# Biases of the first row stage added to x by GpSimd, its FFN weights loaded during the first attention, q and k projections as pairs of 64-column products

### Which function is being tuned?

```python
x = x + attn0(layernorm(x))   # scores multiplied by a decay mask per head, softmax, @ Wo.T + bo
x = x + ffn0(layernorm(x))    # xq, wq: FP6 values in blocks of 32 with a scale; xq @ wq.T + bias
x = x + attn1(layernorm(x))   # attn1(u) = layernorm(u + softmax(q k / 8) v @ Wo.T + bo) * gamma + beta
x = x + ffn1(layernorm(x))    # FP4 values in blocks of 16; silu(gate) * up, down projection
```

### What does the change do?

`rows0` loads both bias rows broadcast over 128 partitions. GpSimd adds the first to each x tile as it arrives, and the second after ScalarE has read the tile for its normalisation; the products of ones and bias rows are gone. The transposed loads of the FFN weights go to the end of SyncE's queue in the first attention, once the mask buffer that they overlay has been read for the last time (after head pair 7 of 8 has been masked). In both attentions each product of the q, k projections with 128 weight columns becomes two with 64 columns, on the two halves of the array's columns, with the same 512 moving columns. Semaphores are shared between stages, which changes no order.

```diff
@@ heads, layer 0
+    if layer == 0:
+        emask = [sb(f"emask{i}", [128, 2 * 4096], F16) for i in range(2)]
...
             for hp in range(NHP):
                 load_emask(sp, hp)
+            prep.sync_end(sp)
+            sp.wait_ge(mk, 64 * (NHP - 1))
+            for c in range(NC):
+                sp.dma_start(out=cm.wf[:, c * D:(c + 1) * D], in_=prep.units[0][1].ap()[:, c * 128:(c + 1) * 128],
+                             transpose=True).then_inc(cm.wf_in, 16)
@@ heads, both layers, qk_project
-            inst = pe.matmul(pqk(i)[:], wqk[hp % 2][:, j * D + c * 128:j * D + c * 128 + 128],
-                             u_fm[:, c * T + ts * 512:c * T + (ts + 1) * 512], start=(c == 0), stop=(c == NC - 1))
+            w0, u = j * D + c * 128, u_fm[:, c * T + ts * 512:c * T + (ts + 1) * 512]
+            pe.matmul(pqk(i)[0:64, :], wqk[hp % 2][:, w0:w0 + 64], u, start=(c == 0), stop=(c == NC - 1),
+                      tile_position=(0, 0))
+            inst = pe.matmul(pqk(i)[64:128, :], wqk[hp % 2][:, w0 + 64:w0 + 128], u, start=(c == 0), stop=(c == NC - 1),
+                             tile_position=(0, 64))
@@ rows0, SyncE
-        for t in range(3):
-            load(t)
-        for c in range(NC):
-            sp.dma_start(out=wf[:, c * D:(c + 1) * D], in_=stg.ap()[:, c * 128:(c + 1) * 128],
-                         transpose=True).then_inc(wf_in, 16)
+        load(0)
+        sp.dma_start(out=bob[:], in_=dA["bo_row"].ap().broadcast_to([128, D])).then_inc(bo_in, 16)
+        load(1)
+        sp.dma_start(out=fbb[:], in_=fb_d.ap().broadcast_to([128, D])).then_inc(fb_in, 16)
+        load(2)
         sp.dma_start(out=bvb[:], in_=dC["bv_row"].ap().broadcast_to([128, D])).then_inc(bv_in, 16)
@@ rows0, GpSimd
-        g.dma_start(out=cm.bo[0][:], in_=dA["bo_row"].ap()).then_inc(row_in, 16)
-        g.dma_start(out=fbr[:], in_=fb_d.ap()).then_inc(row_in, 16)
-        g.dma_start(out=cm.bo[1][:], in_=dC["bo_row"].ap()).then_inc(row_in, 16)
+        def out_bias(t):
+            g.wait_ge(x_in[t % 4], 16 * (t // 4 + 1))
+            g.tensor_tensor(xt[t % 4][:], xt[t % 4][:], bob[:], ALU.add).then_inc(xo, 1)
+        def ffn_bias(t):
+            g.wait_ge(ua, t + 1)
+            g.tensor_tensor(xt[t % 4][:], xt[t % 4][:], fbb[:], ALU.add).then_inc(xf, 1)
...
+        g.dma_start(out=cm.bo[:], in_=dC["bo_row"].ap()).then_inc(cm.bo_in, 16)
+        g.wait_ge(bo_in, 16)
+        out_bias(0)
+        out_bias(1)
+        g.wait_ge(fb_in, 16)
+        for t in range(NT):
+            ffn_bias(t)
+            if t + 2 < NT:
+                out_bias(t + 2)
@@ rows0, VectorE
-                v.wait_ge(x_in[t % 4], 16 * (t // 4 + 1))
+                v.wait_ge(xo, t + 1)
                 v.wait_ge(om, t + 1)
                 v.tensor_add(xt[t % 4][:], po[:], xt[t % 4][:]).then_inc(oa, 1)
...
-                v.wait_ge(ua, k + 1)
+                v.wait_ge(xf, k + 1)
                 v.tensor_add(xt[k % 4][:], pf[:], xt[k % 4][:]).then_inc(fa, 1)
@@ rows0, TensorE
-                pe.wait_ge(row_in, 48)
...
-            inst = pe.matmul(po[:, fsl], ones[0:1, :], cm.bo[0][0:1, fsl], start=False, stop=True)
...
-                    inst = pe.matmul(pf[:, fsl], ones[0:1, :], fbr[0:1, fsl], start=False, stop=True)
```

More of the change, by code:

```diff
@@ L65, in __init__ @@
         self.lst = sp("lst", [128, NT * 16], F32)
-        self.bo = [sp(f"bo{i}", [1, D], BF16) for i in range(2)]
+        self.bo = sp("bo", [1, D], BF16)
         sp.at = SB_LOW + 8192
@@ L72, in __init__ @@
         self.rest = sp.at
+        self.wf = Space(nc, "c_", self.rest)("wf", [128, NC * D], BF16)
+        self.bo_in = nc.alloc_semaphore("bo_row_in")
+        self.wf_in = nc.alloc_semaphore("first_ffn_weight_in")
         self.wo_at = SB_END - NC * D * 2
@@ L76, in __init__, with layer_norm_stats @@
         self.eye_d = nc.inline_tensor(np.eye(128, dtype=BFNP), name="eye_bf")
-        self.qk_in = [[nc.alloc_semaphore(f"qk_weights_in{n}{i}") for i in range(2)] for n in range(2)]
+        self.qk_in = [nc.alloc_semaphore(f"qk_weights_in{i}") for i in range(2)]
+        self.bn = Tally(nc, "half_statistics")
         self.wo_in = [nc.alloc_semaphore(f"wo_in{i}") for i in range(2)]
         self.w_loaded = nc.alloc_semaphore("ffn_weights_in")
-def layer_norm_stats(v, x, lst, c, bn, nbn, mean_var):
+def layer_norm_stats(v, x, lst, c, bn, mean_var):
     for i in range(2):
-        v.bn_stats(lst[:, c + 6 * i:c + 6 * i + 6], x[:, i * 512:(i + 1) * 512]).then_inc(bn, 1)
-    v.wait_ge(bn, nbn)
+        v.bn_stats(lst[:, c + 6 * i:c + 6 * i + 6], x[:, i * 512:(i + 1) * 512]).then_inc(bn.sem, bn.up())
+    v.wait_ge(bn.sem, bn.n)
     v.bn_aggr(lst[:, c + 12:c + 14], lst[:, c:c + 12]).then_inc(mean_var, 1)
@@ L358, in heads @@
         msk = [sb(f"msk{i}", [128, 1024], F32) for i in range(NM)]
-        emask = [sb(f"emask{i}", [128, 2 * 4096], F16) for i in range(2)]
         dm = sb("dm", [16, 8], F32)
@@ L379, in heads @@
     c_in = sem("consts_in")
-    w_in = cm.qk_in[layer]
+    w_in = cm.qk_in
     qk, qe = sem("qk_projected"), sem("qk_copied")
@@ L386, in heads @@
         x_in = [sem(f"x_in{i}") for i in range(4)]
-        bn, mv_s, ln_s, rstd_s, u_s = sem("bn"), sem("mean_var"), sem("ln_var"), sem("rstd"), sem("u_written")
+        mv_s, ln_s, rstd_s, u_s = sem("mean_var"), sem("ln_var"), sem("rstd"), sem("u_written")
         tr, cp = sem("transposed"), sem("u_fm_copied")
@@ L481, in stats @@
                 v.wait_ge(u_s, t - 1)
-            layer_norm_stats(v, xt[t % 4], lst, (t % 2) * 16, bn, 2 * t + 2, mv_s)
+            layer_norm_stats(v, xt[t % 4], lst, (t % 2) * 16, cm.bn, mv_s)
         def normalise(t):
@@ L673, in qk_project @@
                 if i % 8 == 0:
-                    pe.wait_ge(w_in[hp % 2], 32 * (hp // 2 + 1))
+                    pe.wait_ge(w_in[hp % 2], 32 * (layer * NHP // 2 + hp // 2 + 1))
                 if i >= 8:
@@ L756, in rows0 @@
     attn, u_fm, v_all, eye, ones, wo = cm.attn, cm.u_fm, cm.v_all, cm.eye, cm.ones, cm.wo[0]
-    wf, wv = sb("wf", [128, NC * D], BF16), sb("wv", [128, NC * D], BF16)
-    bvb = sb("bvb", [128, D], F32)
-    fbr = sb("fbr", [1, D], BF16)
+    sb.at += 2 * NC * D
+    wf, wv = cm.wf, sb("wv", [128, NC * D], BF16)
+    bvb, bob, fbb = sb("bvb", [128, D], F32), sb("bob", [128, D], F32), sb("fbb", [128, D], F32)
     lsta = sb("lsta", [128, 2 * 16], F32)
@@ L769, in rows0 @@
     pxq, pu = ps("pxq", [128, 1024], BF16), ps("pu", [128, 1024], BF16)
-    wf_in, wv_in, row_in, bv_in = sem("wf_in"), sem("wv_in"), sem("rows_in"), sem("bv_in")
+    wv_in, bv_in, bo_in, fb_in = sem("wv_in"), sem("bv_in"), sem("bo_in"), sem("fb_in")
+    xo, xf = sem("x_out_bias"), sem("x_ffn_bias")
     x_in, st = [sem(f"x_in{i}") for i in range(4)], [sem(f"stored{i}") for i in range(4)]
-    om, oa, bna, mva, rsa, ua = sem("projected"), sem("added"), sem("bn"), sem("mean_var"), sem("rstd"), sem("u")
+    om, oa, mva, rsa, ua = sem("projected"), sem("added"), sem("mean_var"), sem("rstd"), sem("u")
     q, tq, cq = Tally(nc, "r0_quant"), sem("xq_transposed"), sem("xq_copied")
     xq = sem("quantised")
-    fm, fa, bnb, mvb, rsb, ubs = sem("ffn"), sem("ffn_added"), sem("bn1"), sem("mean_var1"), sem("rstd1"), sem("u1")
+    fm, fa, mvb, rsb, ubs = sem("ffn"), sem("ffn_added"), sem("mean_var1"), sem("rstd1"), sem("u1")
     tu, cu, vm, vc = sem("u1_transposed"), sem("u1_copied"), sem("v_projected"), sem("v_copied")
@@ L811, in gpsimd_r0 @@
                             in_=src.ap().rearrange("(c p) f -> p c f", p=128)
-                            [:, :, hp * 128:(hp + 1) * 128]).then_inc(cm.qk_in[1][hp], 16)
+                            [:, :, hp * 128:(hp + 1) * 128]).then_inc(cm.qk_in[hp], 16)
+        g.dma_start(out=cm.bo[:], in_=dC["bo_row"].ap()).then_inc(cm.bo_in, 16)
[7 more added lines that the diff above has]
+                out_bias(t + 2)
     def vector_r0(v):
@@ L843, in vector_r0 @@
                     v.wait_ge(ua, t - 1)
-                layer_norm_stats(v, xt[t % 4], lsta, (t % 2) * 16, bna, 2 * t + 2, mva)
+                layer_norm_stats(v, xt[t % 4], lsta, (t % 2) * 16, cm.bn, mva)
             if 3 <= t:
@@ L854, in vector_r0 @@
                 v.wait_ge(fm, k + 1)
-                v.wait_ge(ua, k + 1)
+                v.wait_ge(xf, k + 1)
                 v.tensor_add(xt[k % 4][:], pf[:], xt[k % 4][:]).then_inc(fa, 1)
                 v.wait_ge(fa, k + 1)
-                layer_norm_stats(v, xt[k % 4], lstb, k * 16, bnb, 2 * k + 2, mvb)
+                layer_norm_stats(v, xt[k % 4], lstb, k * 16, cm.bn, mvb)
     def scalar_r0(s):
@@ L908, in out_project @@
             for g in range(NHP):
-                pe.matmul(po[:, fsl], attn[:, g * T + t * 128:g * T + (t + 1) * 128],
-                          wo[:, g * D + fs * 512:g * D + (fs + 1) * 512], start=(g == 0), stop=False)
-            inst = pe.matmul(po[:, fsl], ones[0:1, :], cm.bo[0][0:1, fsl], start=False, stop=True)
```

(18 more changed lines are left out.)

### What does the profiler show before the change?

The page is one execution under the profiler, slowest core; times in us unless marked ns, Lnnn a source line. Parts: engine busy times, 40 slices in busy tenths (PEclk is TensorE's granted clock), DMA queues, the critical chain, the costliest instruction groups (busy, mean ns, idle before and its releaser), DMA issues. The chain is left out here.

```text
span 2505.6 us, 39942 instructions; the slowest of 8 cores (2489.1 to 2505.6 us)
## 1 busy us (share of the span) xinstructions
PE 2124.2 (85%) x11648; PEld 750.5 (30%) x11648; DVE 1952.9 (78%) x2660; ACT 1521.5 (61%) x1904; POOL 221.8 (9%) x236
## 2 busy tenths in 40 slices
PE   3589999999998399989999999998652899999998
PEld 1232222222222134432222222222110444444444
DVE  4759999999999278759999977773545788888886
ACT  1249999999999144448888888888111333333333
POOL 1000000000000000000000000000212222222222
PEclk9799999999999799999999999999775999999999
DMA  9360222012100922122334323241887000000000
GB/s 177 105 126 1 42 42 42 21 22 42 34 1 1 122 80 77 67 85 83 104 110 110 108 78 78 67 107 54 186 190 170 1 35 35 35 35 26 26 35 26
DMA packets 158353, 174.47 MB, mean 70 GB/s; under 512 B 116256, under 2 KB 120352, under 8 KB 158000
## 3 DMA queue, kind: packets, MB, share of 16 engines
q1 hardware_dynamic: 118816, 148.84, 21.3%
q0 software_dynamic: 39328, 23.08, 6.9%
HBM read 124.58 MB, written 44.70 MB: 68 GB/s over the span
## 5 line engine op out<-in xcount | busy, mean ns | idle before, releaser
L548 DVE TENSOR_TENSOR a_msk<-a_psS,a_emask 128x1024 f32<-128x1024 f32 x512 | 593.6, 1216 | 26.5 <-PE a_psS L708 21.6
L635 ACT ACTIVATE a_ebf<-a_msk 128x1024 bf16<-128x1024 f32 x512 | 532.3, 1053 | 41.2 <-DVE a_msk L548 13.3
L640 ACT ACTIVATE a_ebf<-a_psS 128x1024 bf16<-128x1024 f32 x512 | 505.5, 1028 | 78.9 <-PE a_psS L708 75.8
L707 PE MATMUL a_psS<-a_qb,a_kb 64*128 64x512 bf16 x1024 | 394.1, 385 | 71.9 <-ACT a_ebf L640 41.8
L718 PE MATMUL a_pA<-a_ebf,c_v_all 128*64 128x512 bf16 x1024 | 413.4, 404 | 17.5 <-ACT a_ebf L635 17.0
L719 PE MATMUL a_pA<-a_ebf,c_v_all 128*64 128x512 bf16 x1024 | 414.7, 405 | 0.0
L708 PE MATMUL a_psS<-a_qb,a_kb 64*128 64x512 bf16 x1024 | 397.3, 388 | 0.0
L724 PE MATMUL a_pB<-a_ebf,c_ones 128*64 128x512 bf16 x1024 | 391.8, 383 | 0.0
L723 PE MATMUL a_pB<-a_ebf,c_ones 128*64 128x512 bf16 x1024 | 389.6, 380 | 0.8 <-ACT a_lsum L624 0.2
L679 PE MATMUL a_pj<-c_u_fm,c_wqk 128*128 128x512 bf16 x960 | 325.9, 387 | 11.2 <-DVE a_kb L532 4.2
L707 PEld LDWEIGHTS a_psS<-a_qb,a_kb 64*128 64x128 bf16 x1024 | 94.7, 93 | 491.8 <-issue 491.8
(11 more groups left out here) (155 smaller groups left out, 3021.8 us busy)
## 6 DMA issues: line engine op xcount, KB each, us to landing
xs<-r_xt SPq DMA_DIRECT2D x32, 512.0 KB, 3.4
a_emask<-a_gtab SPq DMA_DIRECT2D x16, 992.0 KB, 9.1
p_wch<-f_wg SPq DMA_DIRECT2D x22, 512.0 KB, 4.7
p_wch<-f_wu SPq DMA_DIRECT2D x22, 512.0 KB, 4.9
p_wch<-f_wd SPq DMA_DIRECT2D x32, 352.0 KB, 3.8
r_xt<-x SPq DMA_DIRECT2D x16, 512.0 KB, 4.1
r_xt<-xs SPq DMA_DIRECT2D x16, 512.0 KB, 4.0
f_xt<-xs SPq DMA_DIRECT2D x16, 512.0 KB, 3.3
```

Of the source, the lines that this page charges most:

```text
L548: v.tensor_tensor(m3, p3, e3, ALU.mult).then_inc(mk, 1)
L635: s.activation(out=ebf[g % NE][:], in_=msk[g % NM][:], func=AF.Exp).then_inc(ex, 1)
L640: s.activation(out=ebf[g % NE][:], in_=psS[g % 2][:], func=AF.Exp, scale=np.float32(0.125)).then_inc(ex, 1)
L707: pe.matmul(psS[g % 2][:, 0:512], k[0:64, ksl], q[0:64, qsl], start=True, stop=True, tile_position=(0, 0))
```

### How long did it take before?

| | |
|---|---|
| time, median of 3 runs | 2498.96 us |
| the profiled execution: time, span of its slowest core | 2507.13 us, 2505.6 us |
| busy: TensorE, VectorE, ScalarE, GpSimd | 2124.2, 1952.9, 1521.5, 221.8 us |
| granted TensorE clock of that core | 0.946 of full speed |
| stretch 140 to 808 us (first attention): PE, VectorE, ScalarE busy | 617.9, 611.9, 593.8 of 668 us |
| stretch 808 to 1065 us (its end and most of the row stage): the same | 208.3, 171.4, 103.8 of 257 us |
| stretch 1300 to 1740 us (second attention): the same | 409.0, 337.4, 377.3 of 440 us |
| a GpSimd product of 128x512 bf16 in the last FFN | mean 1008 ns |

### What did the forecast say?

The prediction took TensorE's product order to decide the attentions, VectorE's masking limiting the first, and the VectorE-ScalarE chain to pace the steady row stage. 7 + 20 + 22 + 2 = 51 us gave 2448 us, between 2420 and 2477.

### Did it help?

New time over old: 0.9884, so faster.

| | before | after |
|---|---|---|
| time, median | 2498.56 us | 2470.61 us |
| ratio, 95% interval | | 0.9884 (0.986 to 0.9907) |
| slowest core of the profiled execution | 2505.6 us | 2462.0 us |
| GpSimd busy on that core | 221.8 us | 296.8 us |

What follows compares the result with a forecast made beforehand.

Steps and rivals of the forecast that it cites:

- the step of the prediction that failed: Row stage, steady state: GpSimd's two passes per tile were said to have slack of several microseconds.
- a higher clock for the first tiles: First row stage: the first tiles run without stalls and at a higher granted clock, within the 22 us expected there.
- The start of the row stage: First row stage: TensorE's 16.37 us bias-row wait and VectorE's 7.62 us wait for the FFN product go; 22 us expected.
- The four bias products per tile: Row stage, steady state: taking them off TensorE brings about 2 us over sixteen tiles; VectorE's projection wait is 0.17 us per tile.
- The pairs: Attentions: about 0.08 us less per group with a projection, up to 27 us per layer; 7 us expected in first, 20 in second.
- The 2 us allowed as a loss: Head of an attention, where 64 projections run back to back: some 2 us taken off the up to 27 us per layer.
- The way to the other side: 64-column pairs take twice one full product, 0.2 us more for 960 products; with GpSimd delaying VectorE, about 2600 us; slower: 0.04.

### Why was the prediction right in direction and too large?

The time fell by 28 us (ratio 0.9884, 0.986 to 0.9907); 51 us was forecast, as 27 us from the attentions, 22 us from the start of the row stage and 2 us from the rest of it. What made the kernel faster are the pairs of 64-column products: alone they brought 43 us. What took part of it back is the new row stage: alone it cost 11.5 us (2506.9 against 2495.4 us).

The measured time lies inside the forecast range of 2420 to 2477 us, but in part by luck: the attentions gave 17 us more than forecast, the row stage over 30 us less, and the errors partly cancel. The likeliest outcome by the forecast, over 2% faster, did not come.

**The main cause of the missing gain: GpSimd's passes hold back VectorE.** This is the step of the prediction that failed. It gave GpSimd's two passes per tile a slack of several microseconds and so no cost. The slack exists for the data: what GpSimd adds is needed only much later. It does not exist for the instruction that VectorE wants to run meanwhile. Most FFN bias passes of 2.35 us (90 of 128 on the eight cores) began within 0.2 us after ScalarE had normalised the tile, which is also when VectorE starts to quantise it, and VectorE's multiplication of 128x32 scales stood until the pass had ended: 1221 ns on average on the slowest core where it took 181 ns before. Of the 128 such operations of the eight cores, 127 began inside a pass, and their median end was 0.04 us after the end of the pass. The operation lies on the chain that sets the tile (addition, statistics, normalisation, quantisation, transposes, next projection), so the tile grew from 13.47 to 15.02 us. With only the FFN bias moved behind the quantisation the operation took 182 ns again, the tile 13.27 us, and the kernel 2440.6 us against 2470.6 us. In the traces 19.4 of these 30 us lie in the eleven tiles and 5.0 us in the first ones, about as much as the gap of 23 us to the forecast. The rest lies outside them, mostly behind the second attention, where no kernel here changes the work and the six traces take 747 to 755 us. With the passes left in place and the scale operation given to ScalarE, the tile took 13.85 us and the kernel 2449.9 us. The new row stage alone, without the pairs, was slower than the kernel before: ratio 1.0045 (1.002 to 1.007).

The Trainium skill states this on the page "SBUF — State Buffer", section "SBUF: two separate sides": VectorE and GpSimd share a pair of SBUF ports as an exclusive lock, and whichever starts first, a GpSimd operation or a VectorE operation in a two-port mode or (against a GpSimd operation that reads SBUF) with two SBUF inputs, has it for its whole instruction, while the other is blocked. The traces agree for two SBUF inputs, and both ways: a product of two SBUF tensors took 2.15 us in place of 1.23 us when a pass lay over it, and the 7 passes of the whole change that began inside such a product all ended 2.20 us after it, up to 3.39 us long in place of 2.35. The scale operation was held as well, but has one tensor as input, in SBUF; by that rule it would have to be of the other kind, in a two-port mode, and no trace here shows that.

**The clock fell too, and why is open.** TensorE's granted clock over the eleven tiles was 1.00 before and 0.94 after (medians of the eight cores), so it ran part of the time at the lower of its levels, 1.2 in place of 2.4 GHz. Ahead of it TensorE waited longer for the quantised tiles: 57.6 us in the whole stage, 18.4 us before. But these waits do not explain the clock: with the FFN bias moved behind the quantisation they were 41.1 us and the clock 0.99, and with the scale operation on ScalarE 29.3 us and the clock 0.83. Nor does the clock explain the tile: at 0.83 it took 13.85 us, at 0.94 with the held operation 15.02 us. It also differs between executions of one kernel: with the FFN bias moved, four cores of one execution had 0.933 to 0.938 over their whole span and the other four 0.947 to 0.950. What 0.94 cost is not shown apart from the held operation. The forecast had a higher clock for the first tiles; it hardly changed, 0.77 before and 0.78 after.

**The start of the row stage: right mechanism, size too large.** 22 us was forecast for the two waits that go, the bias row of the output projection and the FFN weights, and for a higher clock. The first tiles won 10.6 us, and 15.6 us without the held operation (84.4 to 68.8 us). Some 4 us of this may be chance: the old row stage, unchanged, took 80.0 us in the trace of the pairs alone. The wait for the FFN weights did go: TensorE's 11.2 us of waiting for them before became none. What was sized too large is the wait for the bias row. It did not go but changed places: VectorE's first residual addition now waits for GpSimd, which waits for the broadcast of the same row. The timeline after (L819 adds the output bias, L868 is the residual addition):

```profile
812.04 2.33 POOL L819 TENSOR_TENSOR r_xt<-r_xt,r_bob 128x1024 f32<-128x1024 f32 x1 [2.97 <-DMA r_bob<-a_bo_row]
814.55 1.22 DVE L868 TENSOR_TENSOR r_xt<-r_po,r_xt 128x1024 f32<-128x1024 f32 x1 [11.07 <-POOL r_xt L819]
```

From the end of the attention to the first addition it is 10.0 us, after 17.0 us before.

**The four bias products per tile: in line.** 2 us over the stage was forecast for taking them off TensorE, and VectorE's wait of 0.17 us per tile was named as what could go. With the FFN bias moved behind the quantisation the undisturbed tile took 13.20 us, against 13.42 us before. No run took these products away alone.

**The pairs: right mechanism, size too small.** The forecast was 0.08 us for each group with a projection, 27 us at most per attention, of which 7 us in the first and 20 us in the second would count. With the pairs alone in the kernel before, the attentions won 15.3 and 27.8 us, and the kernel 43 us (2452.1 against 2495.4 us, ratio 0.982, 0.9772 to 0.9868). A group with one projection, from scores to scores, took 1.20 us before and takes 1.09 us after:

```profile
502.40 0.39 PE L707 MATMUL a_psS<-a_qb,a_kb 64*128 64x512 bf16 x1
503.60 0.39 PE L707 MATMUL a_psS<-a_qb,a_kb 64*128 64x512 bf16 x1
```

These are two starts before; after, two such starts are 500.32 and 501.41. The difference is 0.11 us and not 0.08: the weighted sum starts 0.08 us earlier, and the sums behind it start 0.22 instead of 0.24 us after it; the last 0.01 us is rounding of the starts. With 336 such groups (448 times six eighths) that is 37 us at most per attention. The page "TensorEngine Tiling (Array Packing)" of the Trainium skill, section "Key Properties", says that a change of the tiling mode (how the array is divided) drains the engine. The trace is in line with it, with a distance of 0.32 us from the full product to the 64-column pair and 0.24 us from pair to pair; that the engine drains, no run here shows.

The first attention was sized too low because VectorE's 1216 ns per mask product were taken as its pace. They are the duration of one product, and products overlap: 512 of 1216 ns would be 623 us, and the row that the prediction read as "594 us busy" has 593.6. The timeline of the kernel before, where no projection stands in the way any more, has 13 of them in one run:

```profile
801.01 14.78 DVE L548 TENSOR_TENSOR a_msk<-a_psS,a_emask 128x1024 f32<-128x1024 f32 x13
```

14.78 / 13 = 1.14 us each, while a group with one projection took TensorE 1.20 us and one with two 1.41 us. The prediction took VectorE as the limit throughout, and it was so only in part. In the middle of the attention 234 of 376 mask products started 1.13 or 1.14 us after the one before, which is VectorE's pace, and 117 after 1.15 to 1.5 us, nearly all of them at TensorE's times; with the change they are 305 and 47. TensorE's saving counted where it had set the pace. In the second attention ScalarE's waits for the scores fell by 32 us (75.8 to 43.7 us), and the attention by 27.8 us.

The 2 us allowed as a loss for the 64 projections at the head of an attention did not show: with the pairs alone that stretch took 26.4 us in layer 1, 26.3 us before.

**The way to the other side** was a pair that takes twice the time of one full product. It did not come: both halves start within 0.01 us of each other, and the next product follows after 0.24 us.

### What carries over to other kernels?

Before giving GpSimd a pass, look not only at when its result is needed but at which VectorE operation runs in that time: place the pass beside operations that the trace shows undisturbed (here the reduction, the reciprocal and additions that read PSUM), not beside one with two SBUF inputs or a small scalar operation on the chain. A small operation whose mean grows several times over and whose end falls on the end of a pass of GpSimd is held, not slow. Between products on parts of the array, give a full product the tiling of its neighbour, and read the pace of an engine from the distance of starts, not from durations.

### What did the runs show of the hardware?

- VectorE against passes of GpSimd of 2.35 us, over the eight cores of the whole change: 120 reductions (one SBUF input of 128x1024) began inside a pass and all took 1.22 us; 57 additions of a PSUM and an SBUF tensor did, 1.22 to 1.23 us; 127 scale operations did and were held to the end of the pass. The 7 products with two SBUF inputs that began inside one took 2.76 to 3.37 us in place of 1.23. With the scale operation on ScalarE 127 reciprocals began inside a pass and took 0.35 to 0.36 us.
- GpSimd against VectorE: the 7 passes that began inside a product with two SBUF inputs ended 2.20 to 2.21 us after the product and took 2.38 to 3.39 us in place of 2.35.
- Granted clock over the eleven tiles, medians of the eight cores of one execution each: 1.00 before, 0.94 after, 0.99 with the FFN bias added later, 0.83 with the scale operation on ScalarE, where TensorE was busy for 144.8 of 150 us. Fewer waits did not go with a higher clock.
- A full product between two forms of tiling cost 0.33 us of TensorE (0.87 us for a group without projection, 1.20 with one); as a pair it costs 0.22 us.
